# Context sums of seven rest tiles as two stacked passes of 128 rows instead of three passes

## The diff under test

The rest tiles of batches 0 to 6 get copies of the last context rows at three places of their half, and marks for each row. The high numerators of the tile's own half are copied by ScalarE into the other half, beside the single rows' own; the context's low part is laid into its high tile, so that two matmuls give what three gave. `counted`, `whole_row`, `turn_sign` and `rest_part` are columns of marks that GpSimd fills once. Three operations of VectorE on these tiles take a mark as scalar, and VectorE gets one operation more on the context. The scores and keys keep their tiles. Of the rest, only semaphores are merged so that the new ones fit, and their counts follow.

```diff
@@ -96,6 +96,8 @@
         gain = lasting.take("gain", [P, 1])
         gk_col = lasting.take("gk_col", [P, 1])
         ones_col = lasting.take("ones_col", [P, 1])
+        rest_marks = lasting.take("rest_marks", [P, 4, 2])
+        counted, whole_row, turn_sign, rest_part = (rest_marks[:, i] for i in range(4))
         stat = lasting.take("stat", [P, MT, 8])
         h_rstd = lasting.take("h_rstd", [P, MT])
         h_mean = lasting.take("h_mean", [P, MT])
@@ -472,6 +474,15 @@
             if u in EARLY_CN.values():
                 return None
             return max(v for v in range(u) if v not in EARLY_CN.values() and v % 3 == u % 3) if u >= 3 else None
+
+        STACKED = rest_tile[:B - 1]
+
+        def own_rows(u):
+
+            b = tiles[u][0]
+            return b % 2, halves[b % 2], halves[1 - b % 2]
+
+        LEFT_STEPS = 4 + 9 * 2 + 2
         def heads_low(head):
@@ -688,6 +699,14 @@
                 cc = slice(c2 * P, (c2 + 1) * P)
                 c_hi, c_lo = context_split(v)
                 hi, lo = numerators(v)
+                if v in STACKED:
+                    pe.wait_ge(doubled, b + 1)
+                    for half in range(2):
+                        hh, dst = slice(half * BANK, (half + 1) * BANK), bank(first + c2 * 2 + half)
+                        pe.matmul(dst, c_lo[:, cc], hi[:, hh], start=False, stop=False)
+                        done = pe.matmul(dst, c_hi[:, cc], lo[:, hh], start=False, stop=t == TT - 1)
+                    done.then_inc(av_mm, 1)
+                    return
                 for half in range(2):
                     hh = slice(half * BANK, (half + 1) * BANK)
                     done = products(pe, bank(first + c2 * 2 + half), c_hi[:, cc], c_lo[:, cc], hi[:, hh], lo[:, hh], t == 0 or v == LAST + PART,
@@ -1168,6 +1187,14 @@
                 i, n = cn_at[s], tiles[s][2]
                 hi, lo = context_split(s)
                 dve.wait_ge(cn_hi_done, i + 1)
+                if s in STACKED:
+                    b, (parity, own, single) = tiles[s][0], own_rows(s)
+                    low_part(dve, lo[single], cn_raw[own, i % 3], hi[own]).then_inc(rest_split, 1)
+                    dve.wait_ge(rest_split, b + 1)
+                    dve.wait_ge(own_copied, b + 1)
+                    dve.scalar_tensor_tensor(out=hi[single], in0=cn_raw[single, i % 3], scalar=rest_part[single, parity:parity + 1],
+                                             in1=hi[single].bitcast(F32), op0=ALU.mult, op1=ALU.add).then_inc(cn_lo_done, 1)
+                    return
                 low_part(dve, lo, cn_raw[0:n, i % 3], hi).then_inc(cn_lo_done, 1)
             def low_fq(b, k):
@@ -1275,6 +1302,11 @@
             def numerator_lo(u):
                 dve.wait_ge(p_hi_done, u + 1)
                 hi, lo = numerators(u)
+                if u in STACKED:
+                    parity = tiles[u][0] % 2
+                    dve.scalar_tensor_tensor(out=lo, in0=ring_slot(u), scalar=whole_row[:, parity:parity + 1],
+                                             in1=hi.bitcast(F32), op0=ALU.mult, op1=ALU.subtract).then_inc(p_lo_done, 1)
+                    return
                 low_part(dve, lo, ring_slot(u), hi).then_inc(p_lo_done, 1)
             def track_sum(u):
@@ -1288,7 +1320,11 @@
                     dve.tensor_tensor(run_sum[0:n], ring_slot(u - 1), ring_slot(u), ALU.add).then_inc(summed, 1)
                 else:
                     dve.wait_ge(summed, sum_count(u - 1))
-                    dve.tensor_tensor(run_sum[0:n], run_sum[0:n], ring_slot(u), ALU.add).then_inc(summed, 1)
+                    if u in rest_tile:
+                        dve.scalar_tensor_tensor(out=run_sum[:], in0=ring_slot(u), scalar=counted[:, b % 2:b % 2 + 1],
+                                                 in1=run_sum[:], op0=ALU.mult, op1=ALU.add).then_inc(summed, 1)
+                    else:
+                        dve.tensor_tensor(run_sum[0:n], run_sum[0:n], ring_slot(u), ALU.add).then_inc(summed, 1)
             def sum_lo():
                 dve.wait_ge(sum_split, 2)
@@ -1836,6 +1872,11 @@
                     act.wait_ge(av_mm, KC * (before + 1))
                 if s in EARLY_CN.values():
                     act.wait_ge(scores_mm, LAST)
+                if s in STACKED:
+                    (parity, own, single), (hi, lo) = own_rows(s), context_split(s)
+                    act.activation(hi, cn_raw[:, i % 3], ACT.Copy, scale=turn_sign[:, parity:parity + 1]).then_inc(cn_hi_done, 1)
+                    act.copy(lo[own], cn_raw[own, i % 3]).then_inc(own_copied, 1)
+                    return
                 act.copy(context_split(s)[0], cn_raw[0:n, i % 3]).then_inc(cn_hi_done, 1)
             def high_fq(b, k):
@@ -1891,6 +1932,13 @@
                 if u >= 2 and before is not None:
                     act.wait_ge(av_mm, KC * (before + 1))
                 act.copy(numerators(u)[0], ring_slot(u)).then_inc(p_hi_done, 1)
+
+            def double_own(u):
+
+                act.wait_ge(p_lo_done, u + 1)
+                parity, own, single = own_rows(u)
+                hi = numerators(u)[0]
+                act.copy(hi[single], hi[own].bitcast(F32)).then_inc(doubled, 1)
             def part_factor():
                 act.wait_ge(part_steps, 1)
@@ -1970,6 +2018,9 @@
                         for v in SUB_IN.get(u, [u]):
                             exponential(v)
                 key_square(s, 1)
+                for u in slots[:1]:
+                    if u - 1 in STACKED:
+                        double_own(u - 1)
                 if s == N - 1:
                     numerator_hi(HELD)
                     exponential(HELD + 2)
@@ -2241,11 +2292,31 @@
+            pool.memset(counted, 1.0).then_inc(consts, 1)
+            pool.memset(whole_row, 1.0).then_inc(consts, 1)
+            pool.memset(turn_sign, 1.0).then_inc(consts, 1)
+            pool.memset(rest_part, 0.0).then_inc(consts, 1)
+            pool.wait_ge(consts, 4 + 4)
             for parity, rows in enumerate(halves):
+                single, count = halves[1 - parity], B // 2
+                at, made = single.start, 4 + 4 + 9 * parity
+                pool.memset(counted[single, parity:parity + 1], 0.0).then_inc(consts, 1)
+                pool.memset(whole_row[at:at + 32, parity:parity + 1], 0.0).then_inc(consts, 1)
+                pool.memset(turn_sign[at:at + count, parity:parity + 1], -1.0).then_inc(consts, 1)
+                pool.memset(rest_part[at:at + 2 * count, parity:parity + 1], -1.0).then_inc(consts, 1)
+                pool.memset(left_mask[rows, parity], 0.0).then_inc(consts, 1)
+                pool.tensor_tensor(left_mask[single, parity], ident[single, at:at + count],
+                                   ident[single, at + count:at + 2 * count], ALU.add).then_inc(consts, 1)
+                pool.wait_ge(consts, made + 6)
+                pool.memset(counted[at:at + count, parity:parity + 1], 1.0).then_inc(consts, 1)
+                pool.memset(rest_part[at:at + count, parity:parity + 1], 0.0).then_inc(consts, 1)
+                pool.tensor_tensor(left_mask[single, parity], left_mask[single, parity],
+                                   ident[single, at + 32:at + 32 + count], ALU.add).then_inc(consts, 1)
+            for parity in range(2):
                 single = halves[1 - parity]
-                pool.memset(left_mask[rows, parity], 0.0).then_inc(consts, 1)
-                pool.tensor_scalar(left_mask[single, parity], ident[single, single.start:single.start + B // 2], LEFT_OUT,
-                                   -LEFT_OUT, ALU.mult, ALU.add).then_inc(consts, 1)
+                pool.wait_ge(consts, 4 + 4 + 9 * 2 + parity)
+                pool.tensor_scalar(left_mask[single, parity], left_mask[single, parity], LEFT_OUT, -LEFT_OUT, ALU.mult,
+                                   ALU.add).then_inc(consts, 1)
             for s in range(N):
                 i = s - 1
                 if i >= 0 and (tiles[i][1] == TT - 1 or i == LAST + PART - 1):
@@ -2555,17 +2626,22 @@
     ctx, half = arr["ctx_1024"], 64
     pairs = range(2, ctx.shape[0], 2)
     rest = np.zeros((ctx.shape[0], 2 * half, ctx.shape[2]), ctx.dtype)
+    count, last = ctx.shape[0] // 2, ctx.shape[0] - 1
     for b in range(ctx.shape[0]):
         own, single = (0, half) if b % 2 == 0 else (half, 0)
         rest[b, own:own + half] = ctx[b, -half - 1:-1]
-        rest[b, single:single + ctx.shape[0] // 2] = ctx[b % 2::2, -1]
+        for at in (single, single + count, single + 32):
+            rest[b, at:at + count] = ctx[b % 2::2, -1]
+    rest_keys, rest = rest, rest.copy()
+    own, single = (0, half) if last % 2 == 0 else (half, 0)
+    rest[last, single + count:single + half] = 0.0
     both = np.stack([np.concatenate([ctx[b, -half - 1:-1], ctx[b + 1, -half - 1:-1]]) for b in pairs])
     laid_out = {
         "x": arr["x"],
         "ctx": arr["ctx_1024"],
         "ctxT": arr["ctx_1024"].transpose(0, 2, 1),
         "rest": rest,
```

(28 more changed lines are left out.)

## The computation

```python
q = rmsnorm((layernorm(x) @ Wq).reshape(B, Sq, H, D), gq)
k = rmsnorm((ctx @ Wk).reshape(B, Skv, H, D), gk)
v = (ctx @ Wv).reshape(B, Skv, H, D)
attn = softmax(einsum('bqhd,bkhd->bhqk', q, k) / sqrt(D))
out = einsum('bhqk,bkhd->bqhd', attn, v) @ Wo        # B=8, Sq=64, Skv=1601, H=16, D=128, context width 256
```

## Where the time went without the edit

| | |
|---|---|
| measured time, median of 3 | 1446.52 us (1446.4 to 1446.58) |
| time of the profiled execution | 1446.46 us |
| its span | 1444.6 us |
| TensorE matmuls, busy | 1428.3 us, 99% of the span, 6925 instructions |
| TensorE weight loads, busy | 1176.1 us, 81% |
| VectorE, busy | 1238.9 us, 86%, 1997 instructions |
| ScalarE, busy | 992.7 us, 69% |
| GpSimd, busy | 149.3 us, 10% |
| TensorE's granted clock | full in all 40 slices |
| chain that ended last | TensorE 79%, VectorE 14%, issue 3%, ScalarE 3% |
| context matmuls (three lines, x400 each) | 156.0, 155.6 and 155.6 us, mean 389 to 390 ns |
| low part of the numerators, VectorE, x104 | 135.3 us, mean 1301 ns |
| low part of the context, VectorE, 128 x 256, between 170 and 1180 us, x95 | 40.2 us, mean 424 ns |
| partition sums on GpSimd, x7 | 6192 to 7183 ns each |

### One profiled run, no edit

How to read it: one execution, slowest core, us unless ns; L and a number is a source line. 1 busy time by engine, 2 the same in 40 slices (tenths; PEclk the granted TensorE clock), 3 DMA queues, 4 the chain that set the end, 5 groups by cost and what they waited for, 6 DMA issues and landing times.

```text
span 1444.6 us, 22392 instructions
## 1 busy us (share of the span) xinstructions
PE 1428.3 (99%) x6925; PEld 1176.1 (81%) x6925; DVE 1238.9 (86%) x1997; ACT 992.7 (69%) x3681; POOL 149.3 (10%) x114
## 2 busy tenths in 40 slices
PE   9999999999999999999999999999999999999998
PEld 7778888888888888888888888888887887888887
DVE  8746888999999999999989999998999899877643
ACT  5676777776777677677776776777676667656432
POOL 2210000002000200020002002000200210011342
PEclk9999999999999999999999999999999999999999
DMA  6542332322222232213321331121211034741000
GB/s 204 179 135 85 100 95 64 90 79 75 79 88 78 71 99 94 71 55 91 97 70 55 109 100 52 63 73 56 70 59 48 30 105 132 248 159 69 9 1 29
DMA packets 105623, 125.17 MB, mean 87 GB/s; under 512 B 10913, under 2 KB 80289, under 8 KB 104353
## 3 DMA queue, kind: packets, MB, share of 16 engines
q1 hardware_dynamic: 98208, 116.40, 26.0%
q10 hardware_dynamic: 7296, 7.34, 1.5%
HBM read 101.59 MB, written 22.12 MB: 86 GB/s over the span
## 4 chain that ended last, share of the span: by engine, by line
PE 79%; DVE 14%; issue 3%; ACT 3%; POOL 0%; DMA 0%; DVEq 0%; ACTq 0%; POOLq 0%
PE ps L36 24%; PE ps L38 24%; PE ps L37 24%; DVE ring L1257 3%; DVE p_lo L42 2%; PE ps L987 2%; PE ps L988 2%; DVE ring L1225 1%; PE ps L1005 1%; PE ps L1006 1%; ACT ps L1866 1%; DVE q_rstd L1137 0%; DVE k_sum L1182 0%; ACT recip L1909 0%; DVE q_n L1092 0%
## 5 line engine op out<-in xcount | busy, mean ns | idle before, releaser
L1866 ACT ACTIVATE ps<-ps 128x128 f32<-128x128 f32 x1212 | 316.4, 261 | 119.2 <-PE ps L38 117.5
L36 PE MATMUL ps<-wk_hi,cT_hi 128*128 128x512 f32 x808 | 315.8, 391 | 1.4 <-ACT sq L1860 0.5
L38 PE MATMUL ps<-wk_hi,cT_lo 128*128 128x512 f32 x808 | 314.5, 389 | 0.0
L37 PE MATMUL ps<-wk_lo,cT_hi 128*128 128x512 f32 x808 | 314.4, 389 | 0.0
L1866 ACT ACTIVATION_READ_ACCUMULATOR ps<-ps 128x1 f32 x1212 | 224.3, 185 | 0.0
L36 PEld LDWEIGHTS ps<-wk_hi,cT_hi 128*128 128x128 f32 x808 | 151.6, 188 | 37.3 <-issue 3.4
L38 PEld LDWEIGHTS ps<-wk_hi,cT_lo 128*128 128x128 f32 x808 | 151.7, 188 | 31.6
L37 PEld LDWEIGHTS ps<-wk_lo,cT_hi 128*128 128x128 f32 x808 | 151.7, 188 | 31.0
L36 PE MATMUL ps<-fq_hi,cT_hi 128*128 128x512 f32 x416 | 161.9, 389 | 0.0
L38 PE MATMUL ps<-fq_hi,cT_lo 128*128 128x512 f32 x416 | 161.9, 389 | 0.0
L37 PE MATMUL ps<-fq_lo,cT_hi 128*128 128x512 f32 x416 | 161.8, 389 | 0.0
(11 more groups left out here) (243 smaller groups left out, 2625.7 us busy)
## 6 DMA issues: line engine op xcount, KB each, us to landing
cT_raw<-in_ctxT SPq DMA_DIRECT2D x96, 128.0 KB, 2.8
cn_raw<-in_ctx SPq DMA_DIRECT2D x96, 128.0 KB, 2.2
row_raw<-in_wgu SPq DMA_DIRECT2D x32, 256.0 KB, 2.8
w_raw<-in_wguT SPq DMA_DIRECT2D x32, 256.0 KB, 2.7
qk_scratch<-folded ACTq DMA_DIRECT2D x8, 896.0 KB, 4.4
fq_raw<-qk_scratch SPq DMA_DIRECT2D x14, 512.0 KB, 3.9
pc_scratch<-pc_out SPq DMA_DIRECT2D x7, 1024.0 KB, 4.2
pc_raw<-pc_scratch SPq DMA_DIRECT2D x8, 896.0 KB, 8.4
```

Source lines behind the costliest of these rows:

```text
L36: pe.matmul(dst, l_hi, r_hi, start=first, stop=False)
L37: pe.matmul(dst, l_hi, r_lo, start=False, stop=False)
L38: return pe.matmul(dst, l_lo, r_hi, start=False, stop=last)
L1866: done = act.activation(head, head, ACT.Square, accum_out=k_sum[:, i, g * GH + h:g * GH + h + 1])
```

## Measured

Slower: a run takes 0.59% more time than it did.

The changed kernel takes 1454.97 us (median of 4 runs, 1453.91 to 1455.52) where the kernel before takes 1446.46 us: 8.5 us slower, ratio 1.0059 with a 95% interval of 1.0047 to 1.0070. The profiled execution has a span of 1452.9 us and a mean granted clock of 0.997.

The account below looks back on a forecast made before the run. The prediction took TensorE, busy 99% of the span, to bound the kernel where the change acts. It summed 1446.5 - 6.4 (matmuls) + 3.4 (new waits) = 1443.5 us, range 1440.6 to 1446.6.

Parts of the forecast that it names:

- 28 matmuls leave, 28 x 0.227 = 6.4 us.: On TensorE, seven rest tiles go from twelve context matmuls to eight, each 0.227 us apart, saving 6.4 us.
- The added 0.42 us pushes the low numerators of batches 0, 2 and 4 to the wrong side.: At these batch ends, VectorE's extra context operation makes the low numerators start after GpSimd's column sum; batch 2's end near 623.1.
- The new wait, counted at 3.0 us for four ends and 0.4 us for three other tiles.: TensorE waits 0.6 to 1.0 us more at ends of batches 0, 2, 4, 6; 3.0 us together, 0.4 us elsewhere.
- VectorE waits for TensorE again later in each batch, so what is left of the gain should stay.: Later in each batch VectorE waits for TensorE again, so the 6.4 us saved less 3.4 us added should remain.
- The rival on the slower side: At batch ends the copy also delays ScalarE's squares and exponentials; each tile costs 1.2 us, 1448.5 us; slower by over 0.2%: 0.11.
- The port that the two engines share: VectorE instructions with two SBUF inputs contend with GpSimd reading SBUF, by issue order; low numerators took 1.22 or 5.60 us.

## Review

### Why the prediction was wrong

**The cause.** The change is slower because VectorE's new operations on the context's low part come too late to get in ahead of GpSimd's column sum at the ends of batches 0, 2, 4 and 6. The first of them, 64 x 256 elements, is then held for 4.74 us instead of the 0.42 us that it takes elsewhere, and the second one and the low numerators have to follow it. At the end of batch 1 they get in ahead, and the sum itself is late. With the new way of making the context's low part alone, all three passes kept and no copy, the kernel took 1453.07 us against 1446.61 us, ratio 1.0044 (1.0029 to 1.0059): 6.5 of the 8.5 us. And the 28 matmuls that the change takes out are worth almost nothing: taken out alone they gave 1.2 us (1445.39 us, ratio 0.9992, 0.9983 to 1.0002).

**"28 matmuls leave, 28 x 0.227 = 6.4 us."** The matmuls left and the pitch is right, but the term was on the wrong path. I took TensorE's 99% for the proof that it sets the pace everywhere. Five of the seven tiles lie at a batch's end, where the kernel before goes from the subtraction of the maximum, which GpSimd's sum holds for 5.49 us, over an exponential, the two steps of the reciprocal and the squares of a key bank to TensorE (345.40, 346.47, 348.41, 349.14 us). No context matmul stands in this chain. From the start of GpSimd's maximum to that key matmul it took 13.46 us at the end of batch 0, and 13.45 us with the matmuls taken out alone; TensorE's wait for the squares rose from 0.5 to 6.5 us in their place. A sixth tile, batch 3's, has such an end behind it, with a wait of 1.2 us there. Only batch 5's four matmuls, 0.9 us, were a gain. This is the first step that failed, and the largest. The key matmul at 349.14 us, 0.3 us late, was in the trace of the kernel before, and I had looked only at the context matmuls.

**"The added 0.42 us pushes the low numerators of batches 0, 2 and 4 to the wrong side."** That VectorE and GpSimd block each other was right, and the order did change, at the ends of batches 0, 2, 4 and 6. What is held and for how long was not. I let the low numerators be the operation that is held, and end 5.6 us after the sum's start. In fact the first context operation is held (64 x 256 elements, 4.74 us), the second one (0.48 us) and the numerators (1.28 us) follow it, and at batch 2's end they ended 6.7 us after the sum's start (627.47 + 1.28 - 622.02). TensorE's next key bank comes 1.2 to 1.6 us later at such an end, and the wait at the copy is 1.6 to 2.0 us, not 0.6 to 1.0 us. Nor is it the added 0.42 us that does it: it is the first operation that loses its place, before the added one begins.

**Why the first context operation loses its place** fits one reading of the traces, which no run shows alone. At all seven tiles it starts 0.03 to 0.04 us after the end of VectorE's operation before it, the mean, while the 128-row operation of the kernel before overlaps the mean and starts 0.08 to 0.09 us after its start where nothing else holds it (738.67 and 738.76 us). At the end of an even batch GpSimd's maximum draws the mean out to as much as 0.98 us, and the sum gets in first. Letting the operation read the rows that it writes changed nothing at the ends of batches 0, 2, 4 and 6 (1454.66 us), where these rows are partitions 64 to 127; at batches 3 and 5, where they are 0 to 63, it overlapped the mean again (745.14 and 745.23 us). So it seems to wait whenever rows that it reads or writes start at partition 64 and those of the mean at 0. ScalarE's high part, which now takes 0.50 us instead of 0.39 us, was ready 0.34 us ahead of the sum at batch 2's end, so that its delay alone doesn't account for it.

**The new wait, counted at 3.0 us for four ends and 0.4 us for three other tiles.** It was 12.6 us. I counted only the wait at the copy (7.7 us) and not the one at the squares behind it (5.4 us), and took it that batch 1 costs nothing: there the low numerators did get in ahead, as I had it, but so did the subtraction, the sum took 8.10 us instead of 6.31 us, and the reciprocal behind it made TensorE wait 2.42 us. The clock then fell to 1.2 GHz, 1.7 us more. In the kernel with the context piece alone the wait there was 1.48 us and the clock did not fall, so this part belongs to the combination of a late sum and a TensorE that arrives 0.9 us earlier.

**"VectorE waits for TensorE again later in each batch, so what is left of the gain should stay."** What is left is negative at the ends; the loss stays in the same way, batch after batch, from 0.4 us at the end of batch 0 to 8.0 us at the last maximum.

**The rival on the slower side** named ScalarE: its copy delaying squares and exponentials, 1.2 us for each tile, 1448.5 us. It had a small part. Alone, the copy gave 1446.83 us, ratio 1.0002 (0.9993 to 1.0011), as it falls into time in which ScalarE waits. Left out of the changed kernel it gained 1.5 us of the 8.5 us (1453.5 us): there it comes behind the late numerators and holds the exponential up, so that the key matmul is 0.24 us later at each of four ends (15.08 against 14.84 us after the start of GpSimd's maximum).

**The port that the two engines share.** The Trainium skill, SBUF — State Buffer, section "Who interferes with whom", says that a VectorE instruction with two SBUF inputs contends with a GpSimd instruction that reads SBUF. The trace agrees, down to an operation of 0.42 us that took 4.74 us. The same section has it that the order of issue decides who blocks, and not the form of the operation. At the end of batch 1 the trace differs, as far as the start drawn for GpSimd can be trusted, which is rough: its sum is drawn from 483.49 us, the subtraction of VectorE from 484.40 us, and it ran in its usual 1.21 us, right behind the low numerators.

**How the parts add up, and what stays open.** The new low part of the context alone costs 6.5 us. With the two passes and the marked numerators on top it is 6.9 us (1453.5 us, the changed kernel without the copy): the 28 matmuls, which give 1.2 us alone, bring 0.4 us of loss there, as the clock falls in this kernel too (0.50 from 494 to 497 us), and such a fall cost 1.7 us in the changed kernel (a mean clock of 0.66 over 5 us). The copy on top brings the last 1.5 us. In two of the changed kernel's four runs the mean clock was 0.999 and the time 1453.91 and 1454.50 us, in the other two, of which one has the profile, 0.997 and 1455.43 and 1455.52 us, so the fall may not come in every run. Open are why the subtraction gets in ahead of the sum at the end of batch 1, when at the end of batch 0 in the kernel before it was held behind numerators that overlapped the sum as long, and the place of the first context operation, for which no run puts it on partitions 0 to 63 at an even batch.

### What to carry to other kernels

A TensorE that is 99% busy can still be held at a few fixed points; before taking matmuls out, look at the first matmul after each of them and at what ends just ahead of it, since a wait of 0.3 us there means, as here, that the saving only lengthens the wait. Where VectorE and GpSimd share a port, the order around the long GpSimd operation is a resource of the schedule: an operation of half a microsecond that misses its place ahead of it takes all the operations queued behind it along. When a wait only moves to another place once the thing waited for is taken away, as here from the copy to the squares, that thing was not what cost the time. And when an experiment rules a cause out, look whether its edit really removed that cause everywhere: here it took the operation off partitions 64 to 127 in odd batches only, and the even ones were those that mattered.

### What the runs showed of the hardware

- A VectorE operation of 64 x 256 elements that begins 0.15 to 0.16 us after GpSimd's column sum took 4.74 us, at the ends of batches 0, 2 and 4, and a 16-column operation 4.50 us at batch 1's.
- VectorE's operations that follow each other closely can keep GpSimd out, but need not: at batch 1's end of the kernel after the sum, drawn from 483.49 us, took 8.10 us, and two operations of 1.27 and 1.21 us went first. At batch 0's end of the kernel before the numerators started at 338.68 us and the sum at 338.90, and the next operation, at 339.82, was held, 5.55 us.
- A VectorE operation on partitions 64 to 127, or one that reads that half and writes the other, did not overlap the mean before it, which starts at partition 0: the mean started at 744.61 us with 0.17 us and the operation at 744.81 us. On partitions 0 to 63 alone it started 0.09 us after the mean's start (745.14 and 745.23 us).
- After 2.42 us without a matmul, TensorE's granted clock fell to 1.2 GHz (0.50 in the rows from 496 to 499 us); after 1.48 us at the same place it stayed at 2.4 GHz.
